# Sums of gathered rows placed by five slots to an unpacking instead of 32/9

### What does this kernel compute?

```python
h = jnp.maximum(_layernorm(x), 0.0)
x = x + attention(h, adj)                    # layer 0
h = jnp.maximum(_layernorm(x), 0.0)
y = h @ weight
p = jnp.maximum(adj @ y + bias, 0.0)         # sum over neighbours
x = x + max_over_neighbours(p, adj)          # row i: max of p[j] where adj[i, j] != 0
```

### What does the change do?

The step of a sum is computed by another factor: the sum of tile `m` stands behind unpacking `(slots up to and with m + m + 8) // 5` where it was `(...) * 9 // 32`. Nothing else changes.

```diff
 def sums_behind(step):
 
-    return [m for m in range(len(Y_SLOTS)) if min((sum(Y_SLOTS[:m + 1]) + m + 8) * 9 // 32, DENSE_BATCHES * BLOCKS - 1) == step]
+    return [m for m in range(len(Y_SLOTS)) if min((sum(Y_SLOTS[:m + 1]) + m + 8) // 5, DENSE_BATCHES * BLOCKS - 1) == step]
```

### What does the profiler show before the change?

How to read it: one execution, slowest core, us unless ns; L and a number is a source line. 1 busy time by engine, 2 the same in 40 slices (tenths; PEclk the granted TensorE clock), 3 DMA queues, 4 the chain that set the end, 5 groups by cost and what they waited for, 6 DMA issues and landing times.

```text
span 2265.2 us, 18555 instructions
## 1 busy us (share of the span) xinstructions
PE 1240.2 (55%) x5026; PEld 654.9 (29%) x5093; DVE 1497.2 (66%) x3498; ACT 464.0 (20%) x1561; POOL 1424.6 (63%) x1465
## 2 busy tenths in 40 slices
PE   3664436663655646642559999922551223683056
PEld 1342114431343313332544444411220101231023
DVE  6998888997665645536359555536785878972154
ACT  0552126531133414551550000000000000000000
POOL 0010477754577757668747766677777777777774
PEclk8987768877777768865779999966785556896578
DMA  9999969989997899952454223242222332322232
GB/s 353 408 378 388 413 186 334 358 347 326 356 389 240 317 390 391 393 185 60 108 148 111 79 86 69 54 92 60 51 70 61 98 79 53 80 52 52 64 93 59
DMA packets 165882, 443.40 MB, mean 196 GB/s; under 512 B 32658, under 2 KB 95941, under 8 KB 132878
## 3 DMA queue, kind: packets, MB, share of 16 engines
q1 hardware_dynamic: 83102, 307.91, 35.7%
q0 software_dynamic: 49360, 108.63, 18.4%
q10 hardware_dynamic: 33312, 25.63, 3.7%
HBM read 404.00 MB, written 37.98 MB: 195 GB/s over the span
## 4 chain that ended last, share of the span: by engine, by line
POOL 41%; issue 17%; PE 16%; DVE 11%; DMA 8%; ACT 4%; SPq 2%; DVEq 0%; ACTq 0%; POOLq 0%
POOL ring L699 15%; POOL rec_all L773 11%; PE psV L1225 10%; POOL ring L773 9%; DMA a_buf<-in_adj 3%; POOL records L685 3%; DMA ring<-h_table,srec 1%; SPq L494 1%; DMA srec<-records 1%; POOL y_table L709 1%; PE psV L1052 1%; PE psH L1108 1%; DVE squares L1499 1%; ACT hn L796 1%; ACT ring L865 1%
## 5 line engine op out<-in xcount | busy, mean ns | idle before, releaser
L699 POOL DMA_INDIRECT ring<-h_table,srec x505 | 496.2, 983 | 217.5 <-issue 151.8
L1052 PE MATMUL psV<-a_buf,bit_ident 128*128 128x512 bf16 x1024 | 325.2, 484 | 202.7 <-DMA a_buf<-in_adj 179.7
L773 POOL DMA_INDIRECT rec_all<-p_table,srec x325 | 322.7, 993 | 99.0 <-issue 96.3
L1246 PE MATMUL psV<-a_buf,trec 128*128 128x512 f32 (+1 forms) x398 | 227.9, 723 | 223.8 <-DVE trec L1729 104.0
L1052 PEld LDWEIGHTS psV<-a_buf,bit_ident 128*128 128x128 bf16 x1024 | 116.2, 116 | 394.3 <-issue 294.3
L732 POOL DMA_INDIRECT ring<-y_table,srec x191 | 185.7, 972 | 60.8 <-issue 59.3
L1225 PE MATMUL psV<-rec_all,a_buf 128*128 128x512 bf16 x869 | 194.1, 379 | 1.2 <-DVE rec_all L1580 0.2
L1246 PEld LDWEIGHTS psV<-a_buf,trec 128*128 128x128 f32 x398 | 90.7, 237 | 359.7 <-issue 156.9
L1108 PE MATMUL psH<-ring,ident 128*128 128x128 f32 x1010 | 154.4, 317 | 71.5 <-DVE trec L1494 37.6
L773 POOL DMA_INDIRECT ring<-p_table,srec x154 | 150.3, 976 | 46.9 <-issue 46.6
L1108 PEld LDWEIGHTS psH<-ring,ident 128*128 128x128 f32 x1010 | 149.4, 232 | 82.0 <-issue 67.4
(11 more groups left out here) (258 smaller groups left out, 2414.8 us busy)
## 6 DMA issues: line engine op xcount, KB each, us to landing
a_buf<-in_adj SPq DMA_DIRECT2D x256, 1024.0 KB
ring<-h_table,srec POOLq DMA_INDIRECT x505
trec<-records ACTq DMA_DIRECT2D x63, 128.0 KB, 4.5
packed<-wbuf ACTq DMA_DIRECT2D x28, 256.0 KB, 7.2
a_buf<-packed SPq DMA_DIRECT2D x7, 1024.0 KB, 5.5
rec_all<-p_table,srec POOLq DMA_INDIRECT x325
h_table<-stage POOLq DMA_DIRECT2D x16, 258.0 KB, 7.9
a_buf<-r_row SPq DMA_DIRECT2D x1, 4096.0 KB, 18.1
```

What stands on the lines that cost most here:

```text
L699: pool.indirect_dma_start(ring[:, A_AT[q] + j, :], None, h_table, bass.IndirectOffsetOnAxis(srec_u[g][:, i, LIST + j:LIST + j + 1], 0)).th ...
L773: pool.indirect_dma_start(ring[:, at + j, 0:D] if at < RING else side[:, at - RING + j, :], None, p_table, bass.IndirectOffsetOnAxis(slot, ...
L1052: last = pe.matmul(psV[n % 2][:, h * BANK:(h + 1) * BANK].rearrange("p (g n) -> p g n", n=P), bit_ident[:, k, :], rows[:, :, k, :], start= ...
L1246: pe.matmul(psO[b % len(psO)][:, 0:width], results[:, n % RESULTS, :], hot[:, c % HOT, at:at + width], start=(ranked_tile(n) == FIRST[g]), ...
```

### How long did it take before?

| what | value |
|---|---|
| time, median of 3 runs | 2264.34 us (2263.12 to 2265.8) |
| the profiled execution's own time | 2266.97 us |
| its span | 2265.2 us |
| mean granted TensorE clock over the span | 0.769 |
| busy: PE, PEld | 1240.2 us (55%), 654.9 us (29%) |
| busy: DVE, ACT, POOL | 1497.2 us (66%), 464.0 us (20%), 1424.6 us (63%) |

### What happened to the run time?

Slower: a run takes 1.1% more time than it did.

| what | before | after |
|---|---|---|
| time, median of 6 runs | 2266.08 us (2263.12 to 2267.13) | 2290.82 us (2287.59 to 2292.39) |
| the profiled execution's own time, its span | 2266.97 us, 2265.2 us | 2291.91 us, 2290.1 us |
| first gather of `y` to first gather of the next stage | 1191.73 to 1508.83: 317.1 us | 1188.30 to 1533.78: 345.5 us |
| from there to the span's end | 756.4 us | 756.3 us |

The ratio is 1.0111, with a 95% interval of 1.0098 to 1.0124: slower by 24.7 us (22 to 28). In the two traces the stretch from the first gather of `y` to the next stage is 28.4 us longer; the part ahead of it, which the edit doesn't touch, is 3.4 us shorter in the profile after (over the five traces of this document the first gather starts anywhere from 1182.24 to 1191.73); and what comes behind is the same to 0.1 us. So the whole loss lies in this stretch.

What follows compares the result with a forecast made beforehand. GpSimd's gathers bound the last sum (about 1483), then TensorE's nine blocks (48.4 us, to near 1531); the next gathers start at about 1538 instead of 1508.8, 29 us more, giving 2294 us, between 2283 and 2307.

Steps and rivals of the forecast that it cites:

- TensorE would be paced by GpSimd: Stretch of the 56 unpacked blocks: one unpacking per five GpSimd issues, 6.44 us of issue against 5.18 us of TensorE.
- GpSimd would stop waiting: Gathers of `y`: GpSimd no longer waits for sums, so 223 issues at 1.288 us end near 1479.
- The landing and the sum behind it: After the last tile's gather: estimated 2.5 us to land and 1.5 us for the sum, VectorE past it at about 1483.
- from about block 11: Block from which TensorE is paced by GpSimd, the three buffers of bits being soon used up.
- The term for the blocks behind the last sum: Blocks 47 to 55, still to be unpacked and multiplied after the last sum: 1.8 us + 9 x 5.18 = 48.4 us.
- The term from TensorE's end to the next gathers: Transposition, store and landing: issue 2.1 us behind the last product, landing estimated at 5 us, next gathers at about 1538.
- The way to the other side: Three buffers absorb VectorE's waits: TensorE ends at 1486, next gathers start near 1494, 2250 us; chance of faster 0.05.

### Why was the prediction right, and where its terms were off?

The main cause of the 24.7 us is the nine blocks that the change leaves behind the last sum (a block is what one unpacking makes and TensorE then multiplies). VectorE works in program order and can't unpack block 47 until the last gather has landed for the sum behind block 46; that was at 1477.07 us, GpSimd issuing without a pause until its last gather, and TensorE needed 52.0 us more (to 1529.05) before the next stage could begin. The change does bring VectorE past the last sum 24.7 us sooner (288.8 us behind the first gather instead of 313.5), as GpSimd no longer waits for sums; the 52.0 us of products behind it outweigh that. With six slots and tiles to an unpacking the last sum stood behind block 39, which cost 35.9 us more (2322.11 us, 60.6 above the kernel before in the same runs), 5.1 us for each of seven further blocks (4.8 by the two traces); leaving the pace at five to a step but standing every sum nine steps later, with no block behind the last, took 2250.08 us, 11.4 us less than the kernel before in the same runs (2261.51 us). There VectorE still waited 41.6 us for gathers (101.8 after the change, 15.9 before). So neither the pace of five nor VectorE's waiting as such is the cost.

Side by side, in us from the first gather of `y` in each trace:

| kernel | blocks behind the last sum | VectorE past the last sum | TensorE's last product ends | next stage's first gather |
|---|---|---|---|---|
| before | 0 | 313.5 | 293.9 | 317.1 |
| after | 9 | 288.8 | 340.8 | 345.5 |
| six slots and tiles to an unpacking | 16 | 288.2 | 374.1 | 378.8 |
| five, every sum nine unpackings later | 0 | 305.7 | 304.2 | 310.6 |
| four slots and tiles to an unpacking | 0 | 292.5 | 296.9 | 301.6 |

(VectorE past the last sum is the start of its next instruction, and TensorE's end is the start of the ScalarE instruction that it releases.) Three of the lines from which the third column is read, from the kernel before, the one with every sum nine unpackings later, and the one with four to an unpacking:

```profile
1505.24 0.60 DVE L1655 TENSOR_SCALAR srec<-srec 128x480 uint32<-128x480 uint32 x2
...
1488.81 0.61 DVE L1655 TENSOR_SCALAR srec<-srec 128x480 uint32<-128x480 uint32 x2
...
1481.34 0.60 DVE L1655 TENSOR_SCALAR srec<-srec 128x480 uint32<-128x480 uint32 x2
```

Less GpSimd's own waits for sums (27.8, 0.4, 0.7, 17.7 and 4.9 us, in the order of the table) that moment comes 285.7 to 288.4 us behind the first gather in all five kernels: GpSimd's issues and its waits set it. The next stage starts 4.7 or 4.8 us behind TensorE where TensorE is last, and 3.6 and 4.9 us behind VectorE where the sums are last.

Point by point:

- That TensorE would be paced by GpSimd, five issues of 1.29 us to a step against 5.18 us: right. VectorE waited for gathers at 33 of 36 sums, 101.8 us together, and TensorE for unpackings 36.6 us (2.1 in the kernel before).
- That GpSimd would stop waiting: right. Its waits for sums before scatters fell from 27.8 us to 0.4 us. Its 223 issues up to the last gather were forecast at 287.2 us and took 284.9 (1188.30 to 1473.16). The landing and the sum behind it were estimates of 2.5 and 1.5 us and took 2.6 and 1.3, so VectorE was past the last sum 2.5 us sooner than forecast (288.8 us behind the first gather instead of 291.3).
- That TensorE would be held back "from about block 11": this step missed. Its first pause behind a wait of VectorE for a gather, 1.74 us, is before block 15, at 1273.14 (shorter and longer ones before blocks 3, 5 and 6 fall ahead of VectorE's first such wait, at 1240.15); the unpacked blocks in hand lasted four blocks longer. The miss didn't reach the sum that gives the time, because the moment of the last sum is set by GpSimd alone.
- The term for the blocks behind the last sum, 48.4 us, was too small: 52.0 us measured. Block 47 began after a pause of 3.33 us and took 8.05 us from its start to block 48's, instead of 5.18; the batch's transposition added about 0.4 us.
- The term from TensorE's end to the next gathers, 2.1 us to the store's issue and 5 us for its landing, was too large: 4.7 us measured. No row showed a landing of 5 us; some 2.6 us is what the runs leave for it.
- That the total came out so close is partly luck: 2.5 us too much up to the last sum, 3.6 too little for the blocks and 2.4 too much for the end nearly cancel. The stretch was forecast to grow by 29 us and grew by 28.4 in the traces; the medians differ by 24.7.
- The way to the other side, three buffers that absorb VectorE's waits, didn't come about: at five issues of 1.28 us against 5.18 us the sums ask for the gathers 1.2 us a step sooner than GpSimd issues them, over some 40 steps, which is far more than three buffers hold, and the wait before the 14-slot sum in mid-stretch alone was 11.89 us. Its figure of 2250 us was nevertheless a fair size for what an order without these waits brings: four slots and tiles to an unpacking took 2245.45 us, 16.1 less than the kernel before in the same runs.

The clock's part can be read from the windows view of the kernel after (stretch, its length, busy us and count of PE, PEld, DVE, ACT and POOL, granted TensorE clock, DMA share, GB/s):

```profile
1478.93:1487.00 8.07, 7.85 (x24) 3.09 (x26) 3.17 (x16) 0.00 (x0) 0.00 (x0) 0.64 0.03 10
1487.00:1529.00 42.00, 41.79 (x193) 19.16 (x195) 10.75 (x50) 1.28 (x2) 0.00 (x0) 1.00 0.02 7
```

After the 3.33 us pause block 47 ran at a mean granted clock of 0.64, a mix of the 1.2 and 2.4 GHz levels (0.50 up to 1484.80, 1.00 from there), and the eight blocks behind it at 1.00, the higher level. The Trainium skill, "TensorE: Matmul & The Clock Gate", Part 1 (the HAM clock gate), says that activity is what releases the throttle; the trace agrees, as the clock came back while the block ran. On the path that ends the stretch the lower clock cost 8.05 - 5.18 = 2.9 us of the 24.7, no more: the blocks that ran long ahead of the last sum (1.3 to 2.8 us longer behind pauses of 3.29 to 4.55 us) delayed nothing, as TensorE had caught up and stood idle before block 47.

The 2.6 us from the end of the last gather's instruction (1473.16) to the sum that reads its rows (1475.76) are on this path as well. The Trainium skill, "Perfetto Trace Analysis", section "DMA Instruction — SWDGE (GPSIMD)", says that such an instruction's end in a profile is the end of descriptor generation, not of the data's movement; the trace agrees with these 2.6 us.

### What carries over to other kernels?

Where an in-order engine deals work that waits for a slow producer between work that feeds another engine, compare both paces in one unit before choosing the spacing: here a block is worth 5.18 / 1.28, about 4, GpSimd issues, and four to a block took 2245.45 us beside 2261.51 for 32/9, where five took 2290.82 beside 2266.08 for 32/9. Price a schedule by its last dependent item: the moment when the producer is done plus everything queued behind that item, and not by the sum of the waits: with every sum nine unpackings later VectorE waited 41.6 us for gathers instead of 15.9, and the kernel was 11.4 us faster than before. Such waits cost little here as long as no work was left over behind the last of them: that kernel took 4.6 us more than the one with four to a block, in which VectorE waited 1.8 us.

### What did the runs show of the hardware that was not expected?

In front of block 47 a pause of 3.33 us was followed by a block of 24 matmuls that took 2.9 us longer (8.05 us instead of 5.18), at a mean granted clock of 0.64: nearly the pause again. But the length of a pause doesn't tell what follows. In the same kernel a pause of 2.56 us (before 1291.42) was followed by a block of the usual length (5.35 us), and one of 4.55 us (before 1383.02) by one only 1.3 us longer (6.67 us). With six slots and tiles to an unpacking, a pause of 2.48 us was followed by a granted clock of 0.54 over the next 3.75 us and a block of 7.04 us (at 1267.25), while one of 3.88 us (before 1225.12) was followed by a block at 1.00 and of 5.34 us. So a pause in a running product had to be read from its own rows here. What decides which pause is followed by the lower clock stays open.
